# First softmax: subtracting the maximum through ScalarE's bias, eight exponentials of 64 columns for one of 512

**Trace summary.** The page is one execution under the profiler, slowest core; times in us unless marked ns, Lnnn a source line. Parts: engine busy times, 40 slices in busy tenths (PEclk is TensorE's granted clock), DMA queues, the critical chain, the costliest instruction groups (busy, mean ns, idle before and its releaser), DMA issues.

```text
span 334.1 us, 10416 instructions
## 1 busy us (share of the span) xinstructions
PE 307.2 (92%) x3806; PEld 249.4 (75%) x3806; DVE 255.4 (76%) x686; ACT 199.9 (60%) x432; POOL 121.3 (36%) x179
## 2 busy tenths in 40 slices
PE   7898999999999999999999999999999898788490
PEld 6766777888788868886888687868786777586380
DVE  0676487978787988788879887888788786767775
ACT  2566475647565756565655566557567648778550
POOL 4014324342524261527151706171615240244243
PEclk9799999999999999999999999999999999979878
DMA  7440065000100010001000100000000000000011
GB/s 206 119 116 18 0 171 159 18 2 18 33 16 0 16 31 16 0 16 31 16 4 16 28 16 15 16 16 16 16 16 2 2 0 5 1 10 24 18 34 47
DMA packets 18198, 10.86 MB, mean 33 GB/s; under 512 B 4544, under 2 KB 17984, under 8 KB 18176
## 3 DMA queue, kind: packets, MB, share of 16 engines
q1 hardware_dynamic: 17632, 10.09, 10.9%
q10 hardware_dynamic: 416, 0.29, 0.3%
q0 software_dynamic: 128, 0.20, 0.3%
HBM read 9.51 MB, written 1.06 MB: 32 GB/s over the span
## 4 chain that ended last, share of the span: by engine, by line
PE 42%; DVE 25%; issue 14%; ACT 7%; POOL 6%; DMA 2%; POOLq 1%; DVEq 1%; SPq 0%
PE AV L982 7%; PE TR L1194 5%; PE AV L983 5%; PE AV L984 5%; PE G L1051 5%; DVE s L638 4%; DVE s L685 4%; DVE mx L680 4%; DVE mx L645 3%; ACT at L391 3%; PE SC L1224 2%; DMA w<-in_WqT 2%; POOL p L537 2%; DVE vbd L692 2%; ACT s L315 2%
## 5 line engine op out<-in xcount | busy, mean ns | idle before, releaser
L558 POOL TENSOR_TENSOR rs<-ve,half 128x1 f32<-128x1 f32 x16 | 8.8, 550 | 113.3 <-DVE ve L828 113.3
L537 POOL TENSOR_TENSOR p<-s,rc 128x512 f32<-128x512 f32 x32 | 33.4, 1044 | 41.0 <-DVE rc L663 40.9
L298 ACT ACTIVATE Y<-AV 128x512 f32<-128x512 f32 x48 | 28.6, 597 | 28.7 <-PE AV L984 27.1
L315 ACT ACTIVATE s<-s 128x512 f32<-128x512 f32 x32 | 20.0, 630 | 28.0 <-DVE s L685 27.9
L528 POOL TENSOR_TENSOR kbd<-ktb,headmask 128x512 f32<-128x512 f32 x32 | 32.7, 1044 | 7.8 <-ACT ktb L307 7.8
L1194 PE MATMUL TR<-wo,at 128*64 128x128 f32 x512 | 31.5, 276 | 3.8 <-ACT at L391 2.7
L1194 PEld LDWEIGHTS TR<-wo,at 128*64 128x64 f32 x512 | 27.6, 137 | 7.5 <-ACT at L391 7.5
L1025 PE MATMUL SC<-Y,xts 128*64 128x256 f32 x256 | 31.4, 386 | 0.7 <-ACT Y L298 0.7
L1166 PEld LDWEIGHTS AV<-pt,V 64*64 64x64 f32 x1024 | 28.3, 134 | 3.8 <-issue 2.7
L1166 PE MATMUL AV<-pt,V 64*64 64x64 f32 x1024 | 30.5, 221 | 0.0
L982 PE MATMUL AV<-xhi,mhi 128*128 128x256 f32 x96 | 30.1, 314 | 0.0
(11 more groups left out here) (168 smaller groups left out, 762.3 us busy)
## 6 DMA issues: line engine op xcount, KB each, us to landing
ctxt<-in_ctxT SPq DMA_DIRECT2D x8, 128.0 KB, 2.2
xk<-in_x SPq DMA_DIRECT2D x8, 128.0 KB, 2.1
w<-in_W SPq DMA_DIRECT2D x1, 1024.0 KB, 5.8
wsel<-in_W2T SPq DMA_DIRECT2D x1, 1024.0 KB, 5.7
out_x<-x SPq DMA_DIRECT2D x16, 64.0 KB, 1.5
xt_in<-in_xTr SPq DMA_DIRECT2D x7, 128.0 KB, 2.7
xts<-in_xT SPq DMA_DIRECT2D x7, 128.0 KB, 2.3
w<-in_WkT SPq DMA_DIRECT2D x2, 256.0 KB, 4.2
```

The costliest lines, as they stand in the source:

```text
L298: A(Y[:, :, u, :], y_bank(u).rearrange("p (a t) -> p a t", a=2), ACT.Copy).then_inc(s["y_sb"], 1)
L315: A(s2[:, J * hh:J * hh + J], s2[:, J * hh:J * hh + J], ACT.Exp).then_inc(s["s2_exp"], 1)
L537: pl.tensor_tensor(p1[:, js, :, :].rearrange("p j b k -> p (j b) k"), s1[:, js, :, :].rearrange("p j b k -> p (j b) k"), rc1[:, js, :].rea ...
```

**Starting point.**

| | before |
|---|---|
| time, median of 3 runs | 336.29 us (335.63 to 336.74) |
| time of the profiled execution | 336.26 us |
| its span | 334.1 us |
| TensorE matmul busy | 307.2 us (92%) |
| VectorE busy | 255.4 us (76%) |
| ScalarE busy | 199.9 us (60%) |
| GpSimd busy | 121.3 us (36%) |
| chain that ended last | TensorE 42%, VectorE 25%, issue 14%, ScalarE 7%, GpSimd 6% |

**Reference program.**

```python
scores = jnp.einsum('bhqd,bhkd->bhqk', q, k)
scores = scores + position_bias
weights = jax.nn.softmax(scores, axis=-1)      # over 64 keys
attn = jnp.einsum('bhqk,bhkd->bhqd', weights, v)
...
x = _layernorm(x + attn @ Wo)
```

**Patch.** The reduction now writes the negated maximum. The subtraction on VectorE is gone, with its semaphore. ScalarE waits for the maximum and runs eight exponentials of 128x64 for a half in place of one of 128x512, each with its own column of `mx1` as bias; the last one raises the semaphore.

```diff
             def exp1(t, hh):
-                act.wait_ge(s["s1_sub"], 2 * t + hh + 1)
-                A(s1[:, 4 * hh:4 * hh + 4], s1[:, 4 * hh:4 * hh + 4], ACT.Exp).then_inc(s["s1_exp"], 1)
+                act.wait_ge(s["s1_mx"], 2 * t + hh + 1)
+                for j in range(4 * hh, 4 * hh + 4):
+                    for b in range(2):
+                        last = A(s1[:, j, b, :], s1[:, j, b, :], ACT.Exp, bias=mx1[:, j, b:b + 1])
+                last.then_inc(s["s1_exp"], 1)
...
-                v.tensor_reduce(mx1[:, js, :].rearrange("p j b -> p (j b)"), flat(s1[:, js, :, :]), axis=AX, op=ALU.max
-                                ).then_inc(s["s1_mx"], 1)
-
-            def sub1(t, hh):
-                dve.wait_ge(s["s1_mx"], 2 * t + hh + 1)
-                js = slice(4 * hh, 4 * hh + 4)
-                v.tensor_tensor(flat(s1[:, js, :, :]), flat(s1[:, js, :, :]), wide(mx1, js), ALU.subtract
-                                ).then_inc(s["s1_sub"], 1)
+                v.tensor_reduce(mx1[:, js, :].rearrange("p j b -> p (j b)"), flat(s1[:, js, :, :]), axis=AX, op=ALU.max,
+                                negate=True).then_inc(s["s1_mx"], 1)
...
                 if nxt:
                     max1(t + 1, 0)
                     max1(t + 1, 1)
-                    sub1(t + 1, 0)
-                    sub1(t + 1, 1)
```

More of the change, by code:

```diff
@@ L195, in build @@
             xt_ld xk_ld ctx_ld xhi_ok xlo_ok xts_ld y_ps y_sb v_ps v_sb kt_ps kt_sb vx_ps vbd_ok kbd_ok
-            s1_ps s1_in s1_mx s1_sub s1_exp s1_sum s1_rc p1_ok pt1_ps pt1_sb av_ps at_sb wo_ps
+            s1_ps s1_in s1_mx s1_exp s1_sum s1_rc p1_ok pt1_ps pt1_sb av_ps at_sb wo_ps
             z1_ok st1_ok mv1_ok ve1_ok rs1_ok x1_ok x1b_ok x1t_ps x1t_sb q_ps q_ok
@@ L887, in _ @@
             max1(0, 0)
-            sub1(0, 0)
             dve.wait_ge(s["wv_hi"], 1)
@@ L894, in _ @@
             max1(0, 1)
-            sub1(0, 1)
             sum1(0, 1)
```

**Effect.** Slower: a run takes 4.2% more time than it did.

The kernel became slower: 350.51 us (median of 4 runs, 348.81 to 350.78) against 336.07 us before in the same comparison, a ratio of 1.0417 (95% interval 1.0379 to 1.0455), or 14.4 us. The prediction was 345 us with a range of 338 to 352.

A forecast was written before the change was run, and what follows sets the result against it. The prediction took hand-offs in which nearly always busy TensorE waits for a ScalarE copy to set the step's length; delays of 8 x 0.7 + 7 x 0.4 = 8.4 us on the time before gave 345 us, range 338 to 352.

The forecast's parts named there:

- That the freed VectorE time is worth almost nothing, except for an earlier start of the even step's first exponential: VectorE, each step: 1.28 us of subtractions removed only lengthens its wait before z1; even step's first exponential starts 0.43 us earlier.
- The length of eight exponentials, 1.7 us: ScalarE, each half: 0.33 + 7 x 0.20 = 1.7 us against 0.63, so 1.1 us more per half.
- Even step: pt2 copies 0.7 us later, TensorE waiting for them: Even step: ScalarE's pt2 copies begin about 0.7 us later; TensorE, already waiting 0.31 us, waits some 0.7 more.
- The second half's eight fit into idle time: Even step: the second half's eight exponentials fit into ScalarE's idle time before the Y copies.
- Odd step: V copy and x1t copy 0.4 us late, TensorE waiting for both: Odd step: sixteen exponentials outlast ScalarE's 1.70 us idle time; both copies come about 0.4 us late and TensorE waits.
- The sum, 8 x 0.7 + 7 x 0.4 = 8.4 us: Whole kernel: eight delays of 0.7 us and seven of 0.4 us add up to 8.4 us of loss.
- The remark that a longer pitch: ScalarE's exponentials: loss slightly above 8.4 us if the pitch on SBUF data with this bias is over 0.20.
- The other side, 334 us: Steps: later waits absorb TensorE's shifts, earlier start and freed VectorE shorten others; near 334 us; faster by over 0.3%: 0.08.

**Why the prediction was right, and where a term was off.**

**The main cause.** The kernel is 14.4 us slower because eight exponentials of 64 columns with a bias column keep ScalarE for 2.01 us where one of 512 columns kept it for 0.63, and in three places a ScalarE copy that TensorE needs stands behind them in ScalarE's list: the `pt2` copies in even steps, the `V` copy in odd steps, and a `V` copy in the first tile, whose softmax is computed ahead of the steps. The steps can be told apart by z1, the first sum of each step on VectorE (`z<-TR,xk`). In the sixteen steps the loss was 10.5 us (0.8 us in nearly every step), and in the first tile 3.6 us. With the change in the steps alone the kernel took 346.62 us, 9.9 above the kernel before; with the change only at one place that has idle time behind it, it took 335.89 us against 336.74 before. So it is the place in ScalarE's order that sets the loss, and not ScalarE's load, which rose only to 69%. The forecast of 345 us had this mechanism and the direction right, but it counted 8.4 us of loss for 14.4 measured, and the time came out 1.5 us below the upper end of the range.

**That the freed VectorE time is worth almost nothing, except for an earlier start of the even step's first exponential.** Right around a single exponential. VectorE did 19.4 us less and waited 18.0 us longer for TensorE before z1. With the subtraction taken out alone and one exponential kept, the kernel took 333.89 us, a gain of 2.8 us, all of it between the z1 of an even step and the next one, where the first exponential started earlier. That gain was smaller than what the eight exponentials cost in the same place. Around eight exponentials with a bias column taking the subtraction out is worth more than the 0.43 us in each of eight steps that the forecast gave it: with the subtraction kept and a constant column as bias the kernel lost 24.5 us, some 10 more than the changed kernel.

**The length of eight exponentials, 1.7 us.** Mis-sized: 2.01 us, so the step from one to the next is 0.24 us and not 0.20. The 0.20 came from the expert stage's activations, which also have a bias column but compute another function (Gelu) and read PSUM; no run tells which of the two makes the difference. Measured apart, the split into eight instructions takes the time from 0.63 to 1.28 us, and the bias column takes it from there to 2.01. The Trainium skill, page "ScalarE: Activation LUTs", section "What ACT_TABLE_LOAD costs", gives 186 ns plus 0.833 ns a column for an activation with immediate scale and bias, some 93 ns more for a pointer operand, and an overlap of about 93 ns between neighbours. The traces agree: 243 ns without and 335 to 349 with the column for 64 columns. An estimate from the page's figures for eight with the column, 333 ns for the first and 240 for each further one, is 333 + 7 x 240 = 2.01 us, and 2.01 us was measured.

**Even step: pt2 copies 0.7 us later, TensorE waiting for them.** The path was right: they came 0.81 us later against z1, and TensorE's wait rose by 0.82 us, from 0.31 to 1.13. That the size came so close is partly luck, because two misses worked against each other: the eight took 0.3 us longer than reckoned, and they began 0.56 us earlier against z1 (2.30 us ahead of it in place of 1.74) where 0.43 was reckoned. The other 0.1 us is that the first of them began before the `at` copy ahead of it had ended (207.47 against 207.59). The second half's eight fit into idle time, as forecast: 0.21 us of it was left.

**Odd step: V copy and x1t copy 0.4 us late, TensorE waiting for both.** The V copy was mis-sized: 0.81 us. The x1t copy came 0.48 us later, but TensorE did not wait for it: its first matmul from x1t began 0.69 us after the copy had ended. Sixteen exponentials took 3.93 us where I had reckoned 3.3 (0.33 + 15 x 0.20). With the idle time used up, nearly all of that 0.6 us could pass to the V copy; what did not pass is that the exponentials began 0.07 us earlier against z1 and the copy overlapped their end by 0.12. With eight exponentials without a bias column (sixteen in 2.45 us) the odd step lost nothing.

**The sum, 8 x 0.7 + 7 x 0.4 = 8.4 us.** The step that failed is that it counts the steps alone. The first tile's softmax runs before them with little else to cover it, and cost 3.6 us: TensorE's V product came 2.04 us later, and after the 2.24 us for which TensorE had stood its granted clock dropped to half, which stretched the next matmuls by 1.59 us. The steps themselves were 10.5 us: step 0 lost nothing, since it has no pt2 copies, and step 14 only 0.4. The remark that a longer pitch (the time from one exponential to the next) would add slightly more was too small as well: with 2.01 us for eight and 3.93 for sixteen, the forecast's own way of adding gives 8 x 0.95 + 7 x 1.0 = 14.6 us for the steps alone. That this would have met the 14.4 us measured would have been luck, as it is 4 us too much in the steps and lacks the first tile. The remaining 0.7 us of difference between the two traces lay ahead of the first changed instruction.

**The other side, 334 us.** TensorE's waits were not absorbed later in the step: intervals between the z1 of neighbouring steps grew by 0.8 us each, evenly, up to step 14.

**What to carry to other kernels.**

Before an instruction is split, find in each place where it stands what is next in that engine's list and who waits for it: the idle time just ahead of that next instruction is all that the split may use for nothing. Price the parts by rows of the same form, source and operands, since for short activations the fixed parts count most: here a bias column took eight exponentials of 64 columns from 1.28 to 2.01 us. Count the places outside the loop as well, where less work covers a longer chain (3.6 of the 14.4 us here), and look at the granted clock after each wait of TensorE that grows: 1.59 of those 3.6 us were matmuls at the lower clock.

**What the runs showed of the hardware.**

- A bias column adds about 0.1 us to an activation of 64 columns (243 to 335 or 349 ns) and 0.09 us to one of 512 (645 to 736 ns): a cost per instruction. Eight of 64 columns in a row took 1.28 us without and 2.01 us with it.
- TensorE's clock fell to its lower level, near 0.5 of full speed, after idle times of 2.24 us (changed kernel) and 2.95 us (subtraction kept, constant bias). With eight exponentials and no bias column the idle time at the same place was 1.48 us, and the clock stayed at 1.00. In the kernel with the constant bias a wait of 1.44 to 1.45 us came in six of the even steps; after two of them the clock fell, to 0.50 and to 0.53, and after the other four it stayed at 1.00, as it did after a wait of 1.84 us in step 14. What tells those steps apart was not tried.
- Around a single exponential taking out VectorE's subtraction is worth 2.8 us, around eight with a bias column 10 us (the kernel was 24.5 us slower than before with the subtraction kept, 14.4 without it). By the z1 rows of the two kernels some 2 of the 10 us lie in the first tile (5.6 against 3.6), about 0.6 in each even step, and some 2.5 in the two falls of the clock. The later start that the subtraction causes is paid where no idle time is left behind the exponentials.
